# Routing in rounds of 4, 4, 8, 8, 8 tiles in both expert layers, with logits in side-by-side strips, an earlier fill of the slots, and four banks for early maxima

### What is the reference?

```python
logits = xt @ wg                                   # (4096, 8), xt is the layer norm of x
probs = softmax(logits); idx = argmax(probs)
mask = one_hot(idx, 8)
locations = cumsum(mask, axis=0) - mask            # rank of a token within its expert
mask = mask * (locations < 512)
gate = sum(probs * mask)
exp_out = einsum("ech,efh->ecf", exp_in, W) + b    # exp_in: the kept tokens by (expert, location)
x = x + 0.5 * (gate * exp_out, sent back to its token)
x = x + attention(layernorm(x))                    # 2 x 2048 tokens, 16 heads of 16, causal
x = x + 0.5 * experts(layernorm(x))
```

### What does the change do?

Both layers now use rounds of 4, 4, 8, 8, 8 tiles. The logits of a block's four tiles go to four strips of 32 rows of one bank, so that two transposes of 128 x 128 turn a round's logits instead of four narrower ones. Choice and slot have one VectorE operation less each. In the first layer the fill of the slots is issued ahead of X's last two parts. In the projection the early chunks may use the two banks of the transposes as well. In the last layer the order on VectorE, TensorE and GpSimd is changed.

```diff
-ROUNDS = 4
+FIRST_SIZES = [BT, BT] + [2 * BT] * 3
 # first layer, SyncE
-            for r in range(2, ROUNDS):
+            load_input(sp, m, io, 2)
+            fill_slots(sp, m, m.XS[0], m.filled[0])
+            for r in range(3, NR):
                 load_input(sp, m, io, r)
-            fill_slots(sp, m, m.XS[0], m.filled[0])
 # first layer, VectorE: the order of the rounds
             moments(0)
             moments(1)
-            for r in range(ROUNDS):
-                choose(r)
-                place(r)
-                moments(r + 2)
+            mo.shift(dve, 0)
+            mo.shift(dve, 1)
+            moments(2)
+            choose(0)
+            place(0)
+            mo.shift(dve, 2)
+            choose(1)
+            place(1)
+            moments(3)
+            choose(2)
+            mo.shift(dve, 3)
+            place(2)
+            moments(4)
+            choose(3)
+            mo.shift(dve, 4)
+            place(3)
+            choose(4)
+            place(4)
 # first layer, GpSimd
+            for r in range(3):
+                mo.gpsimd(pool, r)
             pool.wait_ge(m.filled[0], 16 * FILLS)
+            scatter(0)
+            scatter(1)
+            mo.gpsimd(pool, 3)
+            scatter(2, slice(0, BT))
+            mo.gpsimd(pool, 4)
+            scatter(2, slice(BT, None))
+            scatter(3)
+            scatter(4)
 # both layers: logits, choice and slot
-                    done = pe.matmul(lgt[b * COLS:(b + 1) * COLS, :], m.wg[:, c, :], xt[:, k % 4, c, :],
-                                     start=(c == 0), stop=(c == KC - 1))
+                    for t in range(BT):
+                        done = pe.matmul(lgt[t * COLS:(t + 1) * COLS, b, :], m.wg[:, c, :],
+                                         xt[:, k % 4, c, t * P:(t + 1) * P], start=(c == 0), stop=(c == KC - 1))
...
-                for t in range(BT):
-                    done = pe.transpose(lg[:, r % 2, t, 0:rows // COLS, :].rearrange("p b e -> p (b e)"),
-                                        lgs[0:rows, r % 2, t * P:(t + 1) * P], m.ident_f[0:rows, 0:rows])
+                for b in range(SIZES[r] // BT):
+                    done = pe.transpose(lg[:, r % 2, b, :], lgs[:, r % 2, b, :], m.ident_f[:, :])
...
-                link(nc.vector.tensor_scalar(pick[:, tiles, :], z[:, tiles, :], 0.0, None, ALU.is_ge))
-                link(nc.vector.tensor_tensor(ranked[:, tiles, :], pick[:, tiles, :], m.rank[:, 0:SIZES[r], :], ALU.mult))
+                link(nc.vector.scalar_tensor_tensor(out=ranked[:, tiles, :], in0=z[:, tiles, :], scalar=0.0,
+                                                    in1=m.rank[:, 0:SIZES[r], :], op0=ALU.is_ge, op1=ALU.mult))
...
-                link(nc.vector.tensor_scalar(drop[:, tiles], keep[:, tiles], -2.0 * TOKENS, 2.0 * TOKENS,
-                                             ALU.mult, ALU.add))
-                nc.vector.tensor_tensor(slot[:, tiles], slotf[:, tiles], drop[:, tiles], ALU.add)\
-                    .then_inc(slot_ready, 1)
+                nc.vector.scalar_tensor_tensor(out=slot[:, tiles], in0=keep[:, tiles], scalar=-2.0 * TOKENS,
+                                               in1=slotf[:, tiles], op0=ALU.mult, op1=ALU.add).then_inc(slot_ready, 1)
 # projection, TensorE: which bank a chunk uses, and what it waits for
-        bank = [st.enter_context(nc.psum_tensor(f"pr_b{r}", [P, WIN], F32)) for r in range(2)]
+        bank = [st.enter_context(nc.psum_tensor(f"pr_b{r}", [P, WIN], F32))[:, :] for r in range(2)] \
+            + [xtp[:, c, :] for c in range(KC)]
+        used, in_bank = [0, 1, 2, 3], []
+        for j in range(BLOCKS):
+            kept = range(sum(after[j][:2]) - 2, sum(after[j][:2]) + 2) if j + 1 < BLOCKS else ()
+            for n in range(sum(after[j]) + (LAST_CHUNKS if j == BLOCKS - 1 else 0)):
+                b = next(b for b in used if b < 2 or n not in kept)
+                used.remove(b)
+                used.append(b)
+                in_bank.append(b)
...
-                    if k >= 2:
-                        pe.wait_ge(max_read, k - 1)
-                    chunk_scores(pe, m, 0, k, bank[k % 2], 1, COLS).then_inc(max_ready, 1)
+                    before = last_in(k, (in_bank[k],))
+                    if before is not None:
+                        pe.wait_ge(max_read, before + 1)
+                    if in_bank[k] >= 2 and turned:
+                        pe.wait_ge(xt_ready, turned)
+                    chunk_scores(pe, m, 0, k, bank[in_bank[k]], 1, COLS).then_inc(max_ready, 1)
 # last layer, VectorE
             add(4)
             mo.shift(dve, 1)
+            choose(0)
             add(5)
-            choose(0)
+            place(0)
             add(6)
-            place(0)
+            choose(1)
             add(7)
             mo.combine(dve, 2)
-            choose(1)
+            place(1)
             add(8)
             mo.shift(dve, 2)
-            place(1)
             add(9)
             add(10)
+            choose(2)
             add(11)
+            place(2)
             mo.combine(dve, 3)
-            choose(2)
             add(12)
             mo.shift(dve, 3)
-            place(2)
             add(13)
             add(14)
+            choose(3)
             add(15)
+            place(3)
             mo.combine(dve, 4)
-            choose(3)
             mo.shift(dve, 4)
-            place(3)
             choose(4)
             place(4)
 # last layer, GpSimd
             window(0)
             window(1)
-            mo.gpsimd(pool, 2)
             pool.wait_ge(m.filled[1], 16 * FILLS)
             scatter(0)
             window(2)
             window(3)
+            mo.gpsimd(pool, 2)
             scatter(1)
+            scatter(2, slice(0, BT))
             mo.gpsimd(pool, 3)
-            scatter(2, slice(0, BT))
+            scatter(2, slice(BT, None))
+            scatter(3, slice(0, BT))
             mo.gpsimd(pool, 4)
-            scatter(2, slice(BT, None))
-            scatter(3)
+            scatter(3, slice(BT, None))
             scatter(4)
 # last layer, TensorE (excerpt): a round's logits follow each other, project_rows after them
             turn(2)
-            project_rows(10)
             logits(2)
             turn(3)
+            logits(3)
+            project_rows(10)
+            turn_logits(2)
             project_rows(11)
-            logits(3)
-            turn_logits(2)
+            count(2)
             project_rows(12)
-            count(2)
             project_rows(13)
```

More of the change, by code:

```diff
@@ L120, in load_input @@
 def load_input(eng, m, io, r):
-    per = TILES // ROUNDS
-    eng.dma_start(m.X[:, r * per:(r + 1) * per, 0:D],
-                  io["x"][r * per * P:(r + 1) * per * P, :].rearrange("(i p) d -> p i d", p=P)).then_inc(m.x_in[r], 16)
+    start, stop = sum(FIRST_SIZES[:r]), sum(FIRST_SIZES[:r + 1])
+    eng.dma_start(m.X[:, start:stop, 0:D], io["x"][start * P:stop * P, :].rearrange("(i p) d -> p i d", p=P))\
+        .then_inc(m.x_in[r], 16)
 def constants(nc, m, io):
@@ L251, in first_layer @@
     tag, xs = "f0", m.XS[0]
-    RT = TILES // ROUNDS
     YRING = 4
-    RE = RT * EXPERTS
+    SIZES = FIRST_SIZES
+    NR = len(SIZES)
+    AT = [slice(sum(SIZES[:r]), sum(SIZES[:r + 1])) for r in range(NR)]
+    FIRST = [t.start // BT for t in AT]
     with ExitStack() as st:
@@ L260, in sem @@
             return sems(nc, st, *(f"{tag}_{n}" for n in names))
[L262 to L271, removed]
+        mo = Moments(nc, st, tag, m, SIZES, True)
+        xn = sb("xn", [P, 4, BT, D], F32)
+        xt = sb("xt", [P, 4, KC, BLOCK], F32)
+        lgs = sb("lgs", [P, 2, 2, P], F32)
+        z, ez, pick, ranked, at = (sb(n, [P, TILES, EXPERTS], F32) for n in ("z", "ez", "pick", "ranked", "at"))
+        mask = sb("mask", [P, TILES, EXPERTS], BF16)
+        before = sb("count", [P, NR + 1, EXPERTS], F32)
+        lmax, se, gate, cm, loc, keep, base, slotf = (
+            sb(n, [P, TILES], F32) for n in ("lmax", "se", "gate", "cm", "loc", "keep", "base", "slotf"))
         slot = m.slot
@@ L297, in load_of, with round_of @@
             return next(n for n, (u0, k) in enumerate(LOADS) if u0 <= u < u0 + k)
+        def round_of(k):
+            return next(r for r in range(NR) if FIRST[r] <= k < FIRST[r] + SIZES[r] // BT)
         @block.sync
         def _(sp):
-            for r in range(2, ROUNDS):
+            load_input(sp, m, io, 2)
+            fill_slots(sp, m, m.XS[0], m.filled[0])
+            for r in range(3, NR):
                 load_input(sp, m, io, r)
-            fill_slots(sp, m, m.XS[0], m.filled[0])
             sp.dma_start(weights[:, :, :, :], io["w_t"].rearrange("e (c p) f -> p e c f", p=P)).then_inc(w_loaded, 16)
@@ L327, in wide @@
             def wide(a, r):
-                return a[:, r, :].unsqueeze(2).to_broadcast([P, RT, EXPERTS])
+                return a[:, AT[r]].unsqueeze(2).to_broadcast([P, SIZES[r], EXPERTS])
             def choose(r):
                 dve.wait_ge(lg_ready, r + 1)
```

(153 more changed lines are left out.)

97 lines of the change are left out of this document (42 added, 55 removed).

### What did one profiled run look like?

The page is one execution under the profiler, slowest core; times in us unless marked ns, Lnnn a source line. Parts: engine busy times, 40 slices in busy tenths (PEclk is TensorE's granted clock), DMA queues, the critical chain, the costliest instruction groups (busy, mean ns, idle before and its releaser), DMA issues. The chain is left out here.

```text
span 1185.0 us, 35958 instructions
## 1 busy us (share of the span) xinstructions
PE 1038.8 (88%) x14846; PEld 501.6 (42%) x14846; DVE 885.4 (75%) x2426; ACT 725.5 (61%) x949; POOL 317.9 (27%) x467
## 2 busy tenths in 40 slices
PE   4558587897999999999999999999999999998393
PEld 2337233332444543544444444444354443265173
DVE  5426446777999999999999999999999992066153
ACT  4435354333776767767777777777776778824261
POOL 2730765221111210212211212111021121125645
PEclk9869899997999999999999999999999999999697
DMA  9464376235230320331130132031033000034462
GB/s 341 148 207 152 94 239 201 100 134 145 74 152 5 87 60 7 87 80 24 50 99 8 32 90 69 7 101 48 4 84 80 24 16 9 6 114 139 175 204 75
DMA packets 88783, 111.78 MB, mean 94 GB/s; under 512 B 30895, under 2 KB 72901, under 8 KB 88334
## 3 DMA queue, kind: packets, MB, share of 16 engines
q1 hardware_dynamic: 80256, 91.26, 25.7%
q0 software_dynamic: 6144, 16.28, 4.1%
q10 hardware_dynamic: 2220, 1.96, 0.6%
HBM read 58.56 MB, written 47.33 MB: 89 GB/s over the span
## 5 line engine op out<-in xcount | busy, mean ns | idle before, releaser
L1112 ACT ACTIVATE at_e<-at_s 128x1024 f32<-128x1024 f32 (+3 forms) x640 | 538.0, 895 | 207.7 <-PE at_s L1266 207.5
L590 DVE TENSOR_REDUCE pm<-at_b 128x1 f32<-128x512 f32 x714 | 468.9, 685 | 28.7 <-PE at_b L579 26.6
L579 PE MATMUL at_b<-k,q 96*32 96x512 bf16 (+3 forms) x4704 | 383.8, 353 | 14.4 <-DVE pm L591 5.0
L1266 PE MATMUL at_s<-q,k 99*32 99x512 bf16 (+3 forms) x5120 | 352.6, 349 | 4.7 <-ACT at_e L1112 3.4
L1239 PE MATMUL at_o<-at_e,v 128*32 128x512 f32 (+3 forms) x2560 | 299.6, 530 | 0.0
L1087 POOL TENSOR_SCALAR_AFFINE_SELECT at_e<-at_e 128x256 f32<-128x256 f32 x256 | 102.5, 406 | 595.8 <-ACT at_e L1112 592.8
L579 PEld LDWEIGHTS at_b<-k,q 96*32 96x32 bf16 x4704 | 132.3, 95 | 254.9 <-DVE pm L590 116.4
L591 DVE CUSTOM_DVE_ANT_0 at_junk<-at_b,maskneg 128x128 bf16<-128x128 f32 (+1 forms) x462 | 220.5, 485 | 17.3 <-issue 13.1
L1266 PEld LDWEIGHTS at_s<-q,k 99*32 99x32 bf16 x5120 | 139.6, 97 | 120.8 <-ACT at_e L1112 39.1
L1239 PEld LDWEIGHTS at_o<-at_e,v 128*32 128x32 f32 x2560 | 81.9, 111 | 42.9 <-ACT osb L1103 4.3
L691 POOL TENSOR_TENSOR AT<-pr_rest,AT 128x1024 bf16<-128x1024 f32 x16 | 34.2, 2136 | 66.6 <-ACT AT L742 66.6
(11 more groups left out here) (168 smaller groups left out, 892.6 us busy)
## 6 DMA issues: line engine op xcount, KB each, us to landing
slots<-empty SPq DMA_DIRECT2D x16, 520.0 KB, 7.7
f_xe<-slots SPq DMA_DIRECT2D x14, 520.0 KB, 8.4
q_parts<-AT SPq DMA_DIRECT2D x8, 768.0 KB, 3.6
q<-q_parts SPq DMA_DIRECT2D x32, 192.0 KB, 3.2
k_parts<-AT SPq DMA_DIRECT2D x8, 768.0 KB, 3.6
k<-k_parts SPq DMA_DIRECT2D x32, 192.0 KB, 3.4
f_we<-w_t SPq DMA_DIRECT2D x2, 2048.0 KB, 14.9
slot_rows<-f_ye SPq DMA_DIRECT2D x16, 256.0 KB, 2.1
```

The costliest lines, as they stand in the source:

```text
L579: last = pe.matmul(bank[q:q + cols, 0:width], m.Q[s][0:ROWS, w, h, t % BT * P + q:t % BT * P + q + cols], m.K[s][0:ROWS, c, h, 0:width], s ...
L590: return nc.vector.tensor_reduce(out, bank[:, 0:width], AX.X, ALU.max)
L1112: nc.scalar.activation(ex[n % ERING][:, 2 * half:2 * half + 2, off:WIN], score[half][:, :, off:WIN], ACT.Exp).then_inc(exp_done, 1)
L1266: last = pe.matmul(score[half][k:k + COLS, h, off:WIN], K[s][:, kb // BT, hh, key:key + COLS], Q[s][:, w, hh, off:WIN], start=True, stop=True)
```

### How long did it take before?

| what | before |
|---|---|
| device time, median of 3 | 1186.52 us (1186.51 to 1188.15) |
| the profiled execution's own time | 1186.89 us |
| span of its profile | 1185.0 us |
| TensorE busy | 1038.8 us (88%) |
| VectorE busy | 885.4 us (75%) |
| ScalarE busy | 725.5 us (61%) |
| GpSimd busy | 317.9 us (27%) |

### What was expected?

The prediction saw GpSimd's waits for slots, TensorE's idle time before early score chunks and the last layer's chain of rounds as setting the change: -3.5 - 6.5 + 8.5 = -1.5 us, so about 1185 us, range 1177 to 1192.

### Faster or slower?

The kernel now needs 1.0% more time.

| what | before | changed |
|---|---|---|
| device time, median | 1186.76 us (1186.51 to 1188.15, 4 runs) | 1199.34 us (1198.37 to 1200.40, 4 runs) |
| ratio, 95% interval | | 1.0105 [1.0090, 1.0119] |
| the profiled execution's own time / span | 1186.89 / 1185.0 us | 1200.40 / 1198.7 us |
| TensorE / VectorE busy | 1038.8 / 885.4 us | 1028.7 / 887.1 us |
| last scatter of the first layer begins | 70.39 us | 69.56 us |

The change makes the kernel 12.6 us slower. The table splits that by stretch: up to the first gather 0.9 us are won; from there to the start of the last layer another 7.4 (8.31 - 0.92); the last layer up to its last scatter takes 108.9 us instead of 87.3, so 21.7 are lost; what follows is the same within half a microsecond. The sum is 13.4 of the 13.7 us between the two spans.

A forecast was written before the change was run, and what follows sets the result against it.

The forecast's parts named there:

- three stretches: First layer -3.5 us, projection -6.5 us and last layer +8.5 us, summing to -1.5 us.
- the step that failed: Last layer: cheaper logits against two longer loops; charged as 8.5 us slower, last scatters beginning near 1123.
- The mechanism it named: Last layer: GpSimd gets rstd of round 3 only after four scatters of round 2, so shift 3 falls to near 1088.
- two such loops: Last layer, rounds 3 and 4: slots, four scatters (5.1), power (1.7), then shift; each adds about 7 us.
- The return: Last layer: cheaper logits were to give back only some 3 us a round of what the loops add.
- The first layer: Earlier fill of the slots, some 6 us, less a round 2 stall of about 2 us: about 3.5 us won.
- the issue gaps that the forecast named: First layer, GpSimd: after the first scatter, its 32 scatters run with only issue gaps between them.
- the best of the three terms: Projection: four banks let TensorE run ahead, cutting into 15.0 us of idle time; 6.5 us won.
- The strongest way to a slower time: Projection gives only 2 us since TensorE then waits for ScalarE; time 1189.5 us. Slower by over 0.2%: chance 0.26.
- The cheaper logits: Last layer, TensorE: logits in four column strips side by side take about 0.5 us for a block instead of 1.91.

### Why was the prediction wrong, and where it was right?

The kernel took 1199.3 us where 1185.0 was forecast, with a range of 1177 to 1192. The main cause of the slowdown is the new order of the work on VectorE, GpSimd and TensorE in the last layer: with these three lists put back as they were, and all else as changed, the kernel took 1169.2 us. The orders cost 30.1 us, and everything else in the change together, ScalarE's new order with it, wins 17 us against the kernel before.

The forecast was a sum of three stretches, -3.5 for the first layer, -6.5 for the projection, +8.5 for the last layer. Measured, they are -0.9, -7.4 and +21.7.

The last layer is the step that failed, and it failed in size. The mechanism it named was there. GpSimd's power for round 3, which gives rstd, stands behind four scatters of round 2, and these wait for round 2's slots; VectorE's shift 3 needs the power. So shift 3 came 7.5 us behind those slots (1085.37 against 1077.87), where before it came 3.6 us ahead of them. The forecast charged two such loops, for rounds 3 and 4, at about 7 us each, and took off some 3 us a round that cheaper logits return. Both terms were mis-sized.

A loop was priced as the way from the slots to the shift: 5.1 us for the scatters and 1.7 for the power. That way did take 7.5 us. But the shift had been 3.6 and 3.7 us ahead of the slots, and this lead is lost too: shift 3 fell back by 11.1 us against the slots, and shift 4 by 11.2. The return came to little. From a shift to the slots of its own round it took 19.4 and 15.0 us instead of 17.2 and 18.4, so the two rounds returned 1.3 us, not about 6. And the slots of round 2, which the forecast put at 1081 without a working, where they had been at 1085.62, came no sooner as seen from the layer's start: 49.7 us behind it, against 49.1 before. These add up to the loss: 22.4 - 1.3 + 0.6 = 21.7 us. From the slots of one round to those of the next it took 26.9 and 22.5 us instead of 13.6 and 14.7, and GpSimd stood idle for 45.2 us waiting for slots, against 10.8.

Where the return of round 3 went can be seen on TensorE: its new list has a pass of the output projection between a round's logits and their turn. In round 3, 3.5 us lay between the two; with TensorE's order put back alone it was 0.5 us, and the way from shift 3 to the slots of round 3 took 16.1 us.

What was left out is that three lists each chain a round to the one ahead, and an engine takes its list in order. On GpSimd four scatters stand ahead of the power. On VectorE the place of round 2, which works out its slots, stands ahead of the combine of round 3, which gives the variance for the power. On TensorE the output projection rows that VectorE has yet to add stand behind the logits and counts of round 2. To take away one link leaves the others: with GpSimd's powers moved ahead of the scatters 8.2 us came back, and GpSimd then waited 13.94 us for VectorE's variance; with VectorE's and GpSimd's lists put back 5.6 us, with VectorE then waiting 7.19 and 3.43 us for TensorE's rows and TensorE 3.78 us for VectorE's choice; with TensorE's alone 5.0 us. All three together gave 30.1. So some 19.5 us of the cost (30.1 - 5.6 - 5.0) go only when both sides go. ScalarE's order is worth nothing that shows: 1169.1 us with it put back too. VectorE's list was never put back alone, so how the cost splits between VectorE and GpSimd stays open.

The first layer was forecast to win 3.5 us and won 0.9. The earlier fill did let the first scatter start 4.66 us sooner (about 6 were forecast), but the stall behind it for the slots of round 2 was 4.04 us, not 2. (Besides the issue gaps that the forecast named, two powers of 1.7 us stand between the scatters, before and after alike.) A transfer that ends sooner only brings the next wait forward when slots set the pace.

The projection was the best of the three terms. Four banks were forecast to give 6.5 us; TensorE's idle time ahead of the early chunks of scores fell from 15.0 to 8.8 us, and from the first gather to the start of the last layer, attention included, 7.4 us were won. With two banks again the kernel took 10.5 us more. The strongest way to a slower time, as the forecast saw it, was that this term fails because TensorE then waits for ScalarE; that wait, ahead of the products of q, k and v, went from 6.8 to 7.2 us only, and the term held.

The cheaper logits were right as a price: about 0.5 us for a block was forecast, 0.64 measured, 1.91 before, both at a granted clock of 1.00, or 2.4 GHz (1.08 and 3.59 at 0.50, or 1.2 GHz). The Trainium skill, page TensorEngine Tiling (Array Packing), section When to Use Tiling, states that a left-hand operand with a free dimension of 32 allows fourfold column tiling. The fall from 1.91 to 0.64 us, a factor of 3.0, agrees with strips that run side by side, short of fourfold. A gain in time shows only with the old orders back: there the last layer up to its last scatter took 77.3 us, 10.0 fewer than before. That is the gain of strips, turns and shorter choice and slot together; no run takes them apart.

What the lower clock adds stays open. Extra matmuls in TensorE's gaps raised the granted clock between 1090 and 1115 us from 0.64 to 0.77, and the time fell by 1.2 us, from 1199.3 to 1198.1, which is within the spread of the runs. But round 3's own work on TensorE, about 1086 to 1098 us, had a granted clock of 0.50 with and without them; TensorE had been idle ahead of it for 3.96 and 7.84 us. Its pass of the output projection took 3.78 us there, and the next one, at 1.00, 1.89; its two blocks of logits took 1.08 us each, where 0.64 was seen at 1.00. An estimate from these rows is that the lower clock made these three items 2.8 us longer. With all four old orders back the same two blocks of logits took 0.65 and 0.64 us, so what the clock costs there is a part of the 30.1 us and not a rival to it.

### What carries over to other kernels?

When the order on one engine of a pipeline changes, write down for each engine which item of the next round stands behind which item of this round, and follow the loop through all engines; here the cost priced on one list alone was 8.5 us of the 21.7 that were lost. Count a loop from where the item stood before, with the lead that it loses. Look at the sign of one distance: here, whether the next round's shift starts ahead of this round's slots (before: 3.6 us ahead) or behind them (after: 7.5 us behind). If a change of many parts comes out slower, put back the orders and keep the operations: that turned a loss of 12.6 us into a gain of 17.

### What did the hardware show that was not expected?

A small operation of VectorE can stretch while GpSimd multiplies. Two stretches of the changed kernel's timeline, one operation with and without GpSimd's products beside it:

```profile
1053.66 3.13 DVE L219 TENSOR_SCALAR f_mean<-f_work 128x8 f32<-128x8 f32 x1
1054.24 2.51 POOL L941 TENSOR_TENSOR AT<-AT,w 128x512 f32<-128x512 f32 x2
...
1078.32 0.17 DVE L219 TENSOR_SCALAR f_mean<-f_work 128x8 f32<-128x8 f32 x1
```

A `tensor_scalar` of 128 x 8 took 3.13 us instead of 0.17, and it ends at 1056.79, within 0.05 us of the end of GpSimd's two products (1056.75). A `scalar_tensor_tensor` of the same size took 2.90 us beside the same products in the run with VectorE's and GpSimd's old orders. Beside an earlier pair of products it was otherwise:

```profile
1042.75 2.50 POOL L941 TENSOR_TENSOR AT<-AT,w 128x512 f32<-128x512 f32 x2 [2.77 <-DMA w<-recip_rows]
1042.85 1.21 DVE L1465 TENSOR_TENSOR f_mask<-f_ranked,f_cm 128x32 bf16<-128x32 f32 x1
```

Here VectorE's record starts 0.10 us behind the first product's, and the operation took 1.21 us (0.19 elsewhere). It ends at 1044.06, and 1044.00 is halfway through the pair. The Trainium skill, page SBUF — State Buffer, section Who interferes with whom, states that the two engines share a pair of ports as an exclusive lock, held for a whole instruction, and that VectorE needs it for operations with two inputs in SBUF or in a two-port mode. That VectorE's operation is held to the end of one of GpSimd's agrees with the 1.21 us. The 3.13 us go beyond the rule in two things: the operation was held through both products of a pair, not one, and its record starts 0.58 us before theirs, so which of them had the ports first no row shows; nor does one show whether this operation, with one input, ran in a two-port mode. In the traces of this case an operation that was held and whose record starts ahead of the pair took 2.88 to 3.14 us, to the end of the pair; one whose record starts inside the first product took 1.10 to 1.22, and one that starts inside the second 0.43 and 0.96. Not every operation is held: adds with an input in PSUM took their usual 0.69 us beside such a pair. What this costs on the path was not tried.
